# Two cross-attentions: a reordered first body, one-column products, and three-pass combined weights for layer 0

### What is the reference?

```python
# layer 0: softmax over the queries (axis t), then LayerNorm
q, k, v = x @ Wq0 + bq0, ctx @ Wk0 + bk0, ctx @ Wv0 + bv0
w = softmax(q @ k.T / sqrt(512), axis=queries)
n = layernorm(w @ v + x) * gamma + beta
# layer 1: softmax over the keys, output projection, residual
Q, K, V = n @ Wq1 + bq1, ctx @ Wk1 + bk1, ctx @ Wv1 + bv1
out = n + (softmax(Q @ K.T / sqrt(512), axis=keys) @ V) @ Wo1 + bo1
```

### What was edited?

Layer 0's combined weights are made in three passes from high and low parts of Wq0^T and Wk0^T; these parts are kept in the buffers of xT and y, which are free until the first pair is transposed. Wk0 is loaded first, in two blocks; each of the four blocks of Wq0 is transposed, split and multiplied by itself. The row term u0 is made after the first projection, and most steps of the first body are placed anew. Layer 1's column term, made before by a spread of the sums of Wq1 times beta (q1) and three VectorE dots, is made by twelve one-column products on TensorE. In the body before the last the products pr 2 and pr 3 and VectorE's statistics of block 3 come earlier, and in the last body the product "late 3" comes after the first transposed probabilities.

```diff
-PREP0 = tiles("wqT0", 4) + tiles("wkT0", 2) + tiles("wqk0", 2) + tiles("u0", 1)
-PREP1A = tiles("wqT1", 4) + tiles("wkT1", 2)
-PREP1B = tiles("wvT1", 2) + tiles("wqk1", 2) + tiles("q1", 1)
-PREP1C = [("u1", 0), ("wvo", 0), ("wvo", 1), ("bo1", 0)]
+PREP0 = tiles("wqT0", 4) + tiles("wkT0", 2) + tiles("wqk0", 2)
+PREP1A = tiles("wqT1", 4) + tiles("wkT1", 2) + tiles("wvT1", 2)
+PREP1B = tiles("wqk1", 2)
+PREP1C = [("wvo", 0), ("u1", 0), ("c1", 0), ("wvo", 1), ("bo1", 0)]
...
-LAST = insert_after(LAST, ("s1", 1), [("late", 3)])
+LAST = insert_after(LAST, ("pt", 0), [("late", 3)])
...
+        WQT0, WKT0 = XT, [t[:].rearrange("p a (b c) -> p (a b) c", c=C) for t in Y]
...
+            for c in range(KC):
+                sp.dma_start(wk0_sb[:, c, :], wk0[c * P:(c + 1) * P, :]).then_inc(wk0_loaded[c], 16)
             for k in range(KD):
                 sp.dma_start(wq0_sb[:, k, :], wq0[k * P:(k + 1) * P, :]).then_inc(wq0_loaded[k], 16)
-            sp.dma_start(wk0_sb[:], wk0.rearrange("(k p) e -> p k e", p=P)).then_inc(loaded["wk0"], 16)
...
 # TensorE, prepare0
+                def product_of_block(k):
+                    wait_emptied(pe, it, "wqT0", k)
+                    g, h = divmod(k, 2)
+                    dst = begin(it, "wqk0", g) if h == 0 else at(("wqk0", g))
+                    terms = []
+                    for e in range(KD):
+                        terms += passes([t[:, e, k * P:(k + 1) * P] for t in WQT0], [t[:, e, :] for t in WKT0])
+                    mm = product(dst[:, h * C:(h + 1) * C], terms)
...
+                warm_up(BANK["wqk0", 1], 2)
+                wq_block(0)
+                wq_block(1)
+                for g in range(2):
+                    wait_emptied(pe, it, "wkT0", g)
+                product_of_block(0)
+                wq_block(2)
+                product_of_block(1)
+                wq_block(3)
+                product_of_block(2)
+                product_of_block(3)
...
 # TensorE, first body: one-column products between those of wvo 1
+            def column_products1(it):
+                pe.wait_ge(bq1_complete, 1)
+                dst = begin(it, "c1")
+                weights = [wkT1[:, e, c * P:(c + 1) * P] for c in range(KC) for e in range(KD)]
+                weights += [bk1_col[:, e:e + 1].to_broadcast([P, P]) for e in range(KD)]
+                for n, w in enumerate(weights):
+                    c, e = divmod(n, KD)
+                    mm = pe.matmul(dst[:, c:c + 1], w, betaq[:, e:e + 1], start=e == 0, stop=e == KD - 1)
+                    if n < len(weights) - 1:
+                        yield
+                end(mm, "c1")
+                yield
...
+                if it.before_last:
+                    apply(it, "pr", 2, "wc", WC, WV0)
+                    apply(it, "pr", 3, "wc", WC, WV0)
...
 # ScalarE, finish_first
-                for b in range(2):
-                    round_bank(it, "wc", b, halves(WC[0], b))
+                prepare1b(it, (0, 1))
+                round_bank(it, "wc", 0, halves(WC[0], 0))
+                prepare1b(it, (2, 3))
+                round_bank(it, "wc", 1, halves(WC[0], 1))
                 for j in range(J):
                     bias_of_rows(it, j)
+                bv_wo(it, range(KD))
+                beta_terms(it, range(KD))
+                round_bank(it, "wvo", 0, WVO[0][:, 0, :])
+                copy_bank(it, "u1", 0, u_b[1][:])
                 next_row_terms0(it)
-                copy_bank(it, "u1", 0, u_b[1][:])
-                bv_wo(it)
-                round_bank(it, "wvo", 0, WVO[0][:, 0, :])
+                round_bank(it, "wvo", 1, WVO[0][:, 1, :])
                 row_terms(it, (0, 1), 0)
-                round_bank(it, "wvo", 1, WVO[0][:, 1, :])
...
 # VectorE, norm_and_output and iteration: the dots of row_terms1 are made one at a time
-                row_terms1(it)
-                prepare1b(it)
-                add_betaq(it)
+                row_terms1(it, (0,))
+                prepare1b(it, 0)
                 low(it, "wc", 0, halves(WC[1], 0), halves(WC[0], 0), per=2)
...
+                if it.before_last:
+                    add(3)
+                    statistics(3)
+                    dve.wait_ge(stats_ready, it.times(J, J))
+                    aggregate(1)
                 if it.back:
                     cut_pc(0)
...
 # GpSimd
                     rstd_of(it, 0)
                     if begin_it:
+                        bv_wo_sum(2)
+                        bv_wo_sum(1)
+                        next_column_products(it, (3,))
+                        rstd_of(it, 1)
                         wait_emptied(pool, it, "u1")
                     if not it.before_last:
                         row_products(it, (0, 1), 0)
-                    rstd_of(it, 1)
-                if begin_it:
-                    bv_wo_sums()
+                    if not begin_it:
+                        rstd_of(it, 1)
```

More of the change, by code:

```diff
@@ L81, in insert_after @@
     return order[:at] + extra + order[at:]
-FIRST = insert_after(insert_after(insert_after(front_only(STEADY), ("y", 1), PREP1A + tiles("rb", 1)), ("s0", 1), PREP1B),
-                     ("pr", 3), PREP1C)
+FIRST = insert_after(front_only(STEADY), ("y", 1), tiles("u0", 1) + PREP1A)
+FIRST = insert_after(FIRST, ("s0", 0), tiles("rb", 1))
+FIRST = insert_after(FIRST, ("s0", 1), PREP1B)
+FIRST = insert_after(FIRST, ("pr", 3), PREP1C)
 FIRST = PREP0 + FIRST
@@ L254, in two_cross_attentions @@
         wq0_loaded = [sem(f"wq0_block{k}_loaded") for k in range(KD)]
+        wk0_loaded = [sem(f"wk0_block{c}_loaded") for c in range(KC)]
         loaded = {n: sem(f"{n}_loaded") for n in
-                  ("wk0", "wv0", "rows0", "rows1", "cols", "wq1", "wk1", "wv1", "wo1")}
+                  ("wv0", "rows0", "rows1", "cols", "wq1", "wk1", "wv1", "wo1")}
         ident_ready, consts_ready, zeroed = sem("ident_ready"), sem("consts_ready"), sem("zeroed")
@@ L331, in _ @@
             sp.dma_start(wq1_sb[:], wq1.rearrange("(k p) e -> p k e", p=P)).then_inc(loaded["wq1"], 16)
-            for t, v in ((bq1_b, bq1), (bk1_b, bk1)):
-                sp.dma_start(t[:], v.partition_broadcast(P)).then_inc(loaded["rows1"], 16)
+            sp.dma_start(bk1_b[:], bk1.partition_broadcast(P)).then_inc(loaded["rows1"], 16)
             with nc.allow_non_contiguous_dma("two vectors, one element per partition"):
@@ L338, in _ @@
             sp.dma_start(wv1_sb[:], wv1.rearrange("(k p) e -> p k e", p=P)).then_inc(loaded["wv1"], 16)
+            with nc.allow_non_contiguous_dma("two vectors, one element per partition"):
+                for t, v in ((bq1_col, bq1), (bk1_col, bk1)):
+                    sp.dma_start(t[:], by_partition(v)).then_inc(bq1_loaded, 16)
             def write_r0(ready, spread_before):
@@ L426, in transposes, with weight_product @@
                 end(mm, name, k)
[L428 to L441, removed]
+            def weight_product(it, L, wqT, wkT, k):
+                g, h = divmod(k, 2)
+                dst = begin(it, f"wqk{L}", g) if h == 0 else at((f"wqk{L}", g))
+                for e in range(KD):
+                    mm = pe.matmul(dst[:, h * C:(h + 1) * C], wqT[:, e, k * P:(k + 1) * P], wkT[:, e, :],
+                                   start=e == 0, stop=e == KD - 1)
+                if h == 1:
+                    end(mm, f"wqk{L}", g)
             def spread(it, name, columns):
@@ L451, in transpose_kv, with warm_up, wq_block @@
                                              for e in (2 * g, 2 * g + 1) for c in range(KC)])
-            def warm_up():
-                for _ in range(5):
-                    pe.matmul(psum[0][:], ones_r[:], ones_r[:, 0:1].to_broadcast([P, 512]), start=True, stop=True)
+            def warm_up(bank, times):
+                for _ in range(times):
+                    pe.matmul(psum[bank][:], ones_r[:], ones_r[:, 0:1].to_broadcast([P, 512]), start=True, stop=True)
             def prepare0(it):
+                def wq_block(k):
+                    pe.wait_ge(wq0_loaded[k], 16)
+                    transposes(it, "wqT0", k, [wq0_sb[:, k, e * P:(e + 1) * P] for e in range(KD)])
+                def product_of_block(k):
+                    wait_emptied(pe, it, "wqT0", k)
+                    g, h = divmod(k, 2)
+                    dst = begin(it, "wqk0", g) if h == 0 else at(("wqk0", g))
+                    terms = []
+                    for e in range(KD):
+                        terms += passes([t[:, e, k * P:(k + 1) * P] for t in WQT0], [t[:, e, :] for t in WKT0])
+                    mm = product(dst[:, h * C:(h + 1) * C], terms)
+                    if h == 1:
+                        end(mm, "wqk0", g)
@@ L459, in prepare0 @@
                 pe.wait_ge(ident_ready, 2)
-                for k in range(KD):
-                    pe.wait_ge(wq0_loaded[k], 16)
+                for c in range(KC):
+                    pe.wait_ge(wk0_loaded[c], 16)
                     for e in range(KD):
[L463 to L466, removed]
```

(184 more changed lines are left out.)

36 lines of the change are left out of this document (17 added, 19 removed).

### What does the profiler show before the change?

The page is one execution under the profiler, slowest core; times in us unless marked ns, Lnnn a source line. Parts: engine busy times, 40 slices in busy tenths (PEclk is TensorE's granted clock), DMA queues, the critical chain, the costliest instruction groups (busy, mean ns, idle before and its releaser), DMA issues.

```text
span 680.8 us, 12411 instructions
## 1 busy us (share of the span) xinstructions
PE 667.1 (98%) x4047; PEld 589.4 (87%) x4047; DVE 520.4 (76%) x1227; ACT 424.6 (62%) x1037; POOL 490.3 (72%) x394
## 2 busy tenths in 40 slices
PE   8988999999999999999999999999999999999987
PEld 6975888989898898889889888988989898898976
DVE  4889687877868787786878778796877779687765
ACT  2765666576666747666575766656566665666542
POOL 0566968769596877959687795968778695866762
PEclk9998999999999999999999999999999999999999
DMA  9902005050220505032050503104040401302003
GB/s 296 317 6 77 32 2 171 1 170 0 73 96 0 169 0 170 0 94 76 0 169 0 170 0 121 48 10 159 0 170 0 142 28 40 129 0 78 1 1 124
DMA packets 34657, 53.47 MB, mean 79 GB/s; under 512 B 4560, under 2 KB 12752, under 8 KB 34640
## 3 DMA queue, kind: packets, MB, share of 16 engines
q1 hardware_dynamic: 34640, 53.26, 23.7%
HBM read 36.44 MB, written 16.81 MB: 78 GB/s over the span
## 4 chain that ended last, share of the span: by engine, by line
PE 89%; DVE 5%; POOL 2%; ACT 1%; DMA 1%; issue 1%; SPq 0%; DVEq 0%; POOLq 0%
PE bank L418 77%; PE bank L425 12%; DVE n L898 1%; DMA bk_b<-in_L_xattn_bk_dram 1%; POOL n L1215 1%; DVE stats L1054 1%; POOL wq_sb L1221 1%; DVE x_even L1049 0%; DVE rb L981 0%; DVE xT_lo L874 0%; DVE n L1065 0%; POOL rstd L1227 0%; ACT bank L747 0%; ACT n L715 0%; SPq L322 0%
## 5 line engine op out<-in xcount | busy, mean ns | idle before, releaser
L1234 POOL TENSOR_TENSOR prod<-n,u_b 128x512 f32<-128x512 f32 x64 | 81.5, 1297 | 44.7 <-DVE n L1065 39.3
L872 DVE SCALAR_TENSOR_TENSOR y_lo<-bank,terms,y_hi 128x512 fp32r<-128x512 f32 x64 | 48.0, 749 | 62.8 <-ACT y_hi L665 62.8
L1273 POOL TENSOR_TENSOR r<-r,beta_b 128x512 f32<-128x512 f32 x60 | 76.0, 1298 | 0.0
L1266 POOL TENSOR_TENSOR r<-n,gamma_b 128x512 f32<-128x512 f32 x60 | 75.7, 1299 | 0.0
L665 ACT ACTIVATE y_hi<-bank,terms 128x512 fp32r<-128x512 f32 x64 | 43.9, 686 | 39.9 <-PE bank L418 39.9
L1227 POOL TENSOR_TENSOR rstd<-var_eps,minus_half 128x2 f32<-128x2 f32 x32 | 22.4, 699 | 63.5 <-DVE var_eps L1061 63.4
L667 ACT ACTIVATE pc_hi<-bank 128x512 fp32r<-128x512 f32 x32 | 19.2, 598 | 68.2 <-PE bank L418 68.2
L1038 DVE SCALAR_TENSOR_TENSOR r<-bank,rinv,r 128x512 f32<-128x512 f32 x60 | 44.8, 747 | 11.2 <-PE bank L418 11.2
L418 PE MATMUL bank<-wv_hi,wc_hi 128*128 128x512 f32 x128 | 51.6, 403 | 1.8 <-issue 1.8
L747 ACT ACTIVATE bank<-e,neg 128x256 f32<-128x256 f32 x64 | 29.9, 468 | 35.1 <-DVE neg L1000 35.1
L418 PE MATMUL bank<-xT_hi,wqk_hi 128*128 128x512 f32 x128 | 51.2, 400 | 0.0
(11 more groups left out here) (201 smaller groups left out, 2355.0 us busy)
## 6 DMA issues: line engine op xcount, KB each, us to landing
out_dram<-r SPq DMA_DIRECT2D x15, 1024.0 KB, 5.4
x_even<-in_x_dram SPq DMA_DIRECT2D x8, 1024.0 KB, 7.2
ctxn<-in_ctx_dram SPq DMA_DIRECT2D x16, 512.0 KB, 3.7
x_odd<-in_x_dram SPq DMA_DIRECT2D x8, 1024.0 KB, 7.0
rb<-r_rows SPq DMA_DIRECT2D x15, 256.0 KB, 3.8
wq_sb<-in_L_xattn_Wq_dram SPq DMA_DIRECT2D x4, 256.0 KB, 3.4
wk_sb<-in_L_xattn_Wk_dram SPq DMA_DIRECT2D x2, 512.0 KB, 6.8
wv_sb<-in_L_xattn_Wv_dram SPq DMA_DIRECT2D x2, 512.0 KB, 9.2
```

The lines of the kernel that those rows point to most:

```text
L872: i = dve.scalar_tensor_tensor(dst, src, bias, high.bitcast(F32), ALU.add, ALU.subtract)
L1234: pool.tensor_tensor(prod[j % 2][:], N[:, j, :], u_b[1][:], ALU.mult).then_inc(prod_ready, 1)
L1266: pool.tensor_tensor(r[:, j, :], N[:, j, :], gamma_b[:], ALU.mult).then_inc(scaled_ready, 1)
L1273: pool.tensor_tensor(r[:, j, :], r[:, j, :], beta_b[:], ALU.add).then_inc(resid_ready, 1)
```

### What were the times without the change?

| | before |
|---|---|
| median of 3 runs | 683.93 us (682.66 to 687.15) |
| profiled execution, its own time | 682.88 us |
| its span in the trace | 680.8 us |
| PE busy | 667.1 us (98%) |
| DVE, ACT, POOL busy | 520.4, 424.6, 490.3 us |
| chain that ended last, PE's share | 89% |
| granted PE clock, 55 to 60 / 60 to 65 / 65 to 70 us | 1.00 / 0.66 / 1.00 |

### What was expected?

TensorE, busy 98% of the span, was taken to bound the kernel, leaving gains only in the first and last bodies. 3 + 1.3 + 4.4 - 2 + 1.5 = 8.2 us gave 675.7 us, 1.2% faster; range 672 to 680.5 us.

### Faster or slower?

Run time stayed within half a per cent, down by 0.39%.

The changed kernel takes 681.46 us (median of 20 runs, 679.43 to 683.44), against 683.97 us before (median of 20, 682.66 to 687.15). The ratio is 0.9961, with a 95% interval of 0.9952 to 0.9970: 0.4% faster, where 1.2% was forecast.

The account below looks back on a forecast made before the run.

Parts of the forecast that it names:

- Start: First body's start: three passes save 1.3 us; transposes of x 3 us earlier, limited by x's arrival and VectorE.
- Middle: First body, before the first "pr" product: most of TensorE's idle 1.80 us goes by spreading VectorE's work, 1.3 us won.
- One-column products: First body: twelve one-column products less the q1 spread, and two more warm-up products, cost an estimated 2 us.
- End of the first body: From the bo1 product to the next transposes: earlier GpSimd sums give 2.8 + 1.0 + 0.6 = 4.4 us.
- The clock gain of 1.6 us in that term: End of first body: bo1 product and transposes, at half clock before, get 1.0 and 0.6 us shorter.
- Last bodies: Last bodies: TensorE's 2.0 us wait for VectorE's n shrinks as statistics and "pr" come earlier, 1.5 us won.
- gaps that move instead of closing: Rival: packed VectorE and ScalarE make TensorE wait, one-column products pay full weight loads; 685 us, no separate chance given.

Follow-up runs that it names:

- three variants: Changed kernel with row products before second rstd (678.18 us); with sums cut to 8 columns (676.45); with those row products, larger sum earlier and "late 3" back (678.24).

### Why the prediction missed

The main cause of the small gain: the changed first body brings TensorE to the loop 4.99 us earlier than before (58.09 instead of 63.08 us), but a wait of 2.50 us then stands before the loop's first product, so that a lead of 2.78 us is left. In most runs the clock takes more: 15 of the 20 had a mean granted clock of 0.997 or less and were about 1.9 us longer than the other five. The wait comes from GpSimd's bias sums, moved earlier, which now slow VectorE's normalisations. With GpSimd's row products of layer 1 put ahead of its second rstd (the scale of the layer norm for blocks 2 and 3) the kernel took 678.18 us, and with the sums cut to 8 of 512 columns, which leaves out most of the bias, 676.45 us, against 681.46 us as changed.

Point by point:

- **Start, 3 us forecast, 1.8 us measured.** That three passes cost less than one full-precision product was right: the 16 products with the last two blocks' transposes between them took 6.9 us (8.29 to 15.21 us), where the products alone had taken 7.14; without the transposes (0.72 us) it is 6.2 us, for which the prediction had 5.8. But they could not start much earlier, at 8.29 instead of 9.16 us, since Wk0 now comes first and Wq0's first two blocks were transposed at 6.12 and 7.32 us, each after a wait for its DMA. The limit was not where the prediction put it: TensorE went on to x without a wait, and VectorE's low part held up the first product by 0.31 us only. And 0.49 of the 1.8 us was not saved but moved: the spread of u0, which stood ahead of x before (16.50 to 16.99 us), now stands behind the first projection.
- **Middle, 1.3 us forecast, 2.3 us measured** (a lead of 4.06 us at the first "pr" product less the 1.78 of the start). The whole idle 1.80 us closed, and the spread of q1 (0.35 us) went too; 0.43 us came in with the spread of u0 (23.33 to 23.76 us).
- **One-column products, 2 us forecast as a cost, with two more warm-up products.** The three between two Wvo products take 0.58 us (51.52 to 52.10 us), 0.19 us each, so the twelve cost about 2.3 us, less 0.35 us for the q1 spread (39.27 to 39.62 us before). The warm-up products fell into a wait for a DMA. This term held: about 2 us.
- **End of the first body, 4.4 us forecast, less the 2 us above: the step that failed.** Instead of 2.4 us won, 1.3 us were lost (a lead of 4.06 us at the first "pr" product, 2.78 us at the loop's first). The prediction read the 2.82 us before the bo1 product, and the half clock behind it, as time that comes back when the sums are made earlier. The wait before bo1 did go: bo1 ran in 1.10 instead of 2.07 us. But the sums on GpSimd still last 3.77 us, and now they fall on the first two normalisations, which VectorE needs 3.98 us for instead of 1.0. The second variance, the second rstd, the row products on GpSimd, the row terms on ScalarE and the rounding of the next xT stand one behind the other after that, some by what they need and some by program order alone. So 2.2 of the 4.99 us went back at once. With the sums cut, the normalisations took 1.00 us and the wait was gone; with the row products alone moved forward it was 0.62 us.
- **The clock gain of 1.6 us in that term.** In the profiled execution the clock held and the gain shows. In 15 of 20 runs the mean granted clock was 0.997 or less, and these were about 1.9 us longer than the other five (681.7 against 679.8 us). In three variants with the wait shortened to 0.62 us or removed, none of twelve runs was under 0.999. A run with only "late 3" put back, which has the same 2.50 us wait, was traced with a stretch at half clock right behind it, which cost 1.65 us over the loop's first 24 products. So the median of the changed kernel most likely holds such a stretch too.
- **Last bodies, 1.5 us forecast, 0.2 us measured.** Statistics and products earlier in the body before the last did cut the wait for n from 2.0 to 0.2 us, with 0.9 us of net lead (2.80 to 3.70 us) after a new 0.6 us wait for a low part of "pc". The prediction put no price on the other move, of "late 3" between the two halves of the transposed probabilities: VectorE's output of it, 0.74 us, came to stand before a low part that TensorE needs. With that product alone put back the last body took 26.51 instead of 27.24 us, as long as before the change (26.52).

In the traces the steps add up to 1.8 + 2.3 - 1.3 + 0.2 = 3.0 us, against 8.2 us forecast; of the 5.2 us between them 3.7 us lie in the end of the first body.

The prediction did name the way it went, gaps that move instead of closing, but as a case that ends at 685 us. In truth the gaps moved in part: 2.2 us of the lead went back, and in most runs the clock too, and the rest stayed.

What is left open: the traced execution of the changed kernel is one of those with a full clock, so that the half clock behind its wait is inferred from the mean clock of its runs and from the trace of the run with "late 3" put back, and not seen in a trace of the changed kernel itself. The shares of the start and of the middle were read from the two traces; no run changed them by themselves.

### What carries over to other kernels?

When a wait is to be closed by moving work earlier, follow what the moved work lands on: which instructions of the neighbour engine run in that stretch, and what stands behind them in every engine's program up to the next thing the bottleneck needs. A lead counted at the end of one stage is not yet won; look for the first instruction of the next stage that waits for more than one engine. On an engine that works in order, put what the bottleneck will wait for ahead of what only ends a side computation.

### What did the runs show of the hardware?

- Two VectorE normalisations (tensor_scalar, 128 x 512, SBUF to SBUF) took 1.00 us in the kernel before, with GpSimd idle, and in the run with the sums cut. They took 3.98 us where they started together with 3.77 us of GpSimd additions over SBUF, and ended 0.3 us after these. A row dot with two SBUF inputs took 2.74 instead of 0.68 us beside a GpSimd sum. Additions with one input in PSUM kept their 0.68 us. The Trainium skill, "SBUF — State Buffer", section "Who interferes with whom", says that VectorE and GpSimd share a pair of ports, that a VectorE operation with two SBUF inputs contends with a GpSimd instruction that reads SBUF, and that one in its two-port mode keeps the pair, or waits for it, for a whole instruction. These traces agree with it: 3.98 and 2.74 us beside GpSimd's sums, 1.00 and 0.68 us without.
- TensorE's clock fell behind a gap in some runs and not in others. In one traced run the granted clock was 2.4 GHz through a gap of 2.50 us before the loop's first product, and 1.2 GHz from about 64.5 to 67.9 us, beginning some 1 us after work had gone on, with 1.65 us lost. The trace of the changed kernel has the same gap, and its granted clock stayed at 2.4 GHz. With 0.62 us in its place, or with none there and a gap of 1.52 us some 10 us earlier, the mean clock was 0.999 or 1.00 in all four runs of each. In the kernel before the clock fell within the 2.82 us gap before the bo1 product (0.94 of full speed granted from 60 to 61 us, 0.50 from 61 to 64 us).
- A full-precision product with one moving column costs 0.19 us between larger ones. The row sum by twelve of them is cheap in work, but not free on the engine that bounds the kernel: 2.3 us.
